# Moving the loop boundary of ScalarE and VectorE one place forward in a fused attention and FFN kernel

**Profile.** The page is one execution under the profiler, slowest core; times in us unless marked ns, Lnnn a source line. Parts: engine busy times, 40 slices in busy tenths (PEclk is TensorE's granted clock), DMA queues, the critical chain, the costliest instruction groups (busy, mean ns, idle before and its releaser), DMA issues.

```text
span 4933.6 us, 70260 instructions
## 1 busy us (share of the span) xinstructions
PE 4135.6 (84%) x17522; PEld 1484.2 (30%) x17522; DVE 3823.1 (77%) x4863; ACT 3729.7 (76%) x6655; POOL 2382.7 (48%) x3621
## 2 busy tenths in 40 slices
PE   3798788888888888888888888888888888888887
PEld 1233222332233233223323322322332232233234
DVE  7895487878878887887888788788878878888733
ACT  1221398888888888888888888888888888888841
POOL 6300005436544743654564374456437445643764
PEclk9898799999999999999999999999999999999988
DMA  5324323112121211222112121211312121121135
GB/s 208 137 119 174 94 48 64 35 27 44 26 46 27 36 37 25 48 52 43 30 31 39 27 46 27 39 35 28 70 27 46 27 36 37 24 46 27 21 146 200
DMA packets 128905, 283.43 MB, mean 57 GB/s; under 512 B 31089, under 2 KB 37745, under 8 KB 121713
## 3 DMA queue, kind: packets, MB, share of 16 engines
q1 hardware_dynamic: 128624, 280.95, 23.8%
HBM read 189.76 MB, written 91.10 MB: 57 GB/s over the span
## 4 chain that ended last, share of the span: by engine, by line
PE 31%; issue 21%; ACT 13%; DVE 12%; POOL 9%; ACTq 1%; DMA 1%; DVEq 1%; POOLq 0%; SPq 0%
PE bank L1506 7%; PE pv_ps L1538 7%; ACT max_ps L1223 7%; PE max_ps L1553 5%; ACT prob L1213 5%; PE s_ps L1524 5%; DVE neg_max L1293 4%; PE bank L1488 3%; POOL z L1116 3%; POOL z L1064 2%; DVE att L1331 2%; POOL tmp L1064 2%; PE bank L1480 1%; PE bank L1457 1%; POOL hid L1064 1%
## 5 line engine op out<-in xcount | busy, mean ns | idle before, releaser
L1293 DVE TENSOR_REDUCE neg_max<-max_ps 128x1 f32<-128x1024 f32 x1536 | 1866.3, 1218 | 467.2 <-PE max_ps L1553 452.3
L1213 ACT ACTIVATE prob<-s_ps 128x512 f32<-128x512 f32 x3072 | 1764.5, 623 | 466.4 <-PE s_ps L1524 457.1
L1223 ACT ACTIVATE max_ps<-max_ps,neg_max 128x1024 f32<-128x1024 f32 x1536 | 1710.0, 1113 | 123.6 <-DVE neg_max L1293 121.4
L1524 PE MATMUL s_ps<-q_st,k_st 99*128 99x512 bf16 x3072 | 1175.4, 392 | 88.0 <-ACT prob L1213 61.9
L1553 PE MATMUL max_ps<-k_st,q_st 96*128 96x512 bf16 x3072 | 952.9, 392 | 324.3 <-ACT max_ps L1223 299.9
L1538 PE MATMUL pv_ps<-prob,v_t 128*32 128x512 f32 x6144 | 851.7, 628 | 1.0 <-ACT prob L1213 1.0
L1116 POOL TENSOR_TENSOR z<-tmp 128x256 f32<-128x256 f32 x144 | 100.8, 728 | 1429.1 <-DVE tmp L1391 1427.2
L1524 PEld LDWEIGHTS s_ps<-q_st,k_st 99*128 99x128 bf16 x3072 | 298.9, 97 | 1137.1 <-ACT prob L1213 864.6
L1064 POOL TENSOR_TENSOR tmp<-hid 128x512 f32<-128x512 f32 (+1 forms) x288 | 336.6, 1225 | 599.1 <-ACT hid L1198 584.7
L1331 DVE SCALAR_TENSOR_TENSOR att<-v,w_pe,att 128x496 f32<-128x496 f32 (+3 forms) x768 | 588.7, 767 | 0.1
L1506 PE MATMUL bank<-z,w_fc 128*128 128x256 f32 (+3 forms) x2304 | 516.7, 359 | 46.5 <-DVE v L1359 24.7
(11 more groups left out here) (131 smaller groups left out, 3845.5 us busy)
## 6 DMA issues: line engine op xcount, KB each, us to landing
parts_scratch<-parts SPq DMA_DIRECT2D x48, 768.0 KB, 4.3
q_st<-parts_scratch SPq DMA_DIRECT2D x288, 128.0 KB, 6.8
k_st<-parts_scratch SPq DMA_DIRECT2D x288, 128.0 KB, 7.3
xa<-in_x SPq DMA_DIRECT2D x32, 1024.0 KB, 7.6
norm<-inv_scratch SPq DMA_DIRECT2D x384, 64.0 KB, 2.0
x_scratch<-xa SPq DMA_DIRECT2D x16, 1024.0 KB, 4.1
x<-x_scratch SPq DMA_DIRECT2D x12, 1024.0 KB, 5.6
fc_freq_scratch<-fc_f SPq DMA_DIRECT2D x3, 3072.0 KB, 9.8
```

What stands on the lines that cost most here:

```text
L1213: nc.scalar.activation(prob[c % 2][:, h, :], s_ps[i % 2][:], ACT.Exp).then_inc(prob_ready, 1)
L1223: nc.scalar.activation(max_ps[unit % 2][:], max_ps[unit % 2][:], ACT.Exp, bias=neg_max[:, odd, unit:unit + 1], accum_out=row_sum[:, odd, u ...
L1293: nc.vector.tensor_reduce(neg_max[:, odd, unit:unit + 1], max_ps[unit % 2][:], op=ALU.max, axis=AX.X, negate=True).then_inc(max_ready, 1)
L1524: nc.tensor.matmul(s_ps[i % 2][:], k_st[u][0:KS, h, P * m:P * m + P], q_st[u][0:KS, h, HALF * hf:HALF * hf + HALF], start=True, stop=True) ...
```

**Old kernel.**

| | before |
|---|---|
| median of 3 runs | 4941.92 us |
| profiled execution's own time | 4935.37 us |
| span in the profile | 4933.6 us |
| mean granted TensorE clock | 0.956 |
| TensorE matmul busy | 4135.6 us (84%) |
| VectorE busy | 3823.1 us (77%) |
| ScalarE busy | 3729.7 us (76%) |
| GpSimd busy | 2382.7 us (48%) |
| chain that ended last | PE 31%, issue 21%, ACT 13%, DVE 12%, POOL 9% |

**Task.**

```python
y = silu(conv1x1(gn(x), cv1_w))               # 256 channels
a, bf = y[:, :128], y[:, 128:]
for i in range(3):                            # layers, with weights of their own
    # attention: 4 heads, keys of 16, values of 32, 1024 positions,
    # plus a 3x3 depthwise convolution of v, then a projection
    bf = bf + attention(bf, qkv_w[i], proj_w[i], pe_w[i])
    # FFN: 128 -> 340, gelu, 4x4 windows: rfft2, times cw, irfft2, 340 -> 128
    bf = bf + fmffn(bf, fc1_w[i], fc1_b[i], cw[i], fc2_w[i], fc2_b[i])
out = x + silu(conv1x1(concat([a, bf]), cv2_w))
```

**Patch.**

`ACT_TURN` goes from 31 to 30 and `DVE_TURN` from 52 to 51. The order of the instructions on every engine and all waits stay as they are; only the point at which the two loops jump back is another. On VectorE the boundary moves from behind to in front of the read-out of the last FFN product (`fc2`, n = 3, at chunk 12, head 3, which is place 51), which waits for TensorE. On ScalarE it moves from behind to in front of place 30: the exponential of scores 30 and the sum that follows it.

```diff
 SUM_LAG = 2
 SPLIT_LAG = 2
 UNIT_LEAD = 8
-ACT_TURN, DVE_TURN = 31, 52
+ACT_TURN, DVE_TURN = 30, 51
```

**Outcome.** The edit saved 1.7% of the run time.

The kernel after takes 4856.55 us, the median of 4 runs (4854.47 to 4862.82), against 4940.51 us for the kernel before (4 runs, 4934.11 to 4947.36). The ratio is 0.9832, with a 95% interval of 0.9815 to 0.9849: 84 us less.

What follows compares the result with a forecast made beforehand. No single engine bounds the kernel: TensorE, VectorE and ScalarE pass two score buffers round a ring. 21 x (1.69 + 0.2) = 40 us, cut to 37 for later waits, gives 4905 us, range 4885 to 4930.

Steps and rivals of the forecast that it cites:

- the direction and the place: Whole kernel: faster by over 0.3%, chance 0.86, mainly from VectorE's jump behind the read-out of the last FFN product.
- That the jump fits under the wait: VectorE, ahead of the FFN read-out: a jump of about 2.6 us fits in its 5.76 us wait for TensorE.
- The value of VectorE's jump: Behind the FFN read-out: ScalarE's whole 1.69 us stall comes back in each loop, and TensorE's next scores that much earlier.
- The deduction for later waits: After the jumps: later waits swallow a little of the gain, TensorE being 84% busy; 40 us becomes 37 us.
- ScalarE's jump: Before exponential 31: its 1.07 us would lie in the 1.67 us wait for scores 30, worth about 0.2 us a loop.
- The alternative named in the prediction: Both boundaries: all of VectorE's 2.62 us and ScalarE's 1.07 us come back, 77 us, giving 4865 us; held unlikely.
- The count: Whole kernel: the gain per loop was multiplied by 21 loops.

**Why the prediction was wrong: the direction and the place were right, the size was less than half.**

**The main cause.** All of the gain comes from VectorE's jump leaving the path: with its boundary alone moved the kernel took 4856.66 us, as with both (4856.55), 80 us less than the kernel before (4937.02 us, 25 runs). The jump kept VectorE idle for 2.4 to 2.6 us right behind a read-out, with the next scores ready; in front of that read-out it lies under a wait of 5.76 us. It was a delay of VectorE, and a delay alone brings most of the time back: when useless operations of 2.33 us were put in the place where the jump had been, 64 of these 80 us were lost again, and with one of 1.17 us 35 us. The 16 us that the longer delay did not bring back stay open.

**That the jump fits under the wait** was right: the wait ahead of the read-out is 5.76 us in both traces.

**The value of VectorE's jump: the step that failed.** The prediction took from it ScalarE's stall, 1.69 us for each loop, 35 us in all. The measured value was 3.8 us for each of 20 jumps. ScalarE's stall is only what the lateness cost at the first engine it met, and the direct part of the gain was near it: when the two maxima were done, VectorE was 1.82 us ahead of its old schedule. But the lead did not stop there. Right behind them VectorE splits the row maxima, in 1.5 us instead of 1.9, and then its lead was 2.26 us; the rest came later. The two kernels with a useless operation show what VectorE's time costs there with all that follows from it: 1.25 and 1.35 us of run time for each microsecond. By that, 20 jumps of 2.4 to 2.6 us are an estimated 60 to 70 us. This price contains falls of TensorE's clock: with the delay of 1.17 us the clock fell in 18 of 20 pairs behind a wait of TensorE of 1.70 us, where it had waited 0.94 us without the delay, and in the traces the whole difference (25 us) is in longer matmuls.

**The deduction for later waits** had the wrong sign. The prediction took 3 us off because a busy TensorE would swallow part of the gain. The lead grew instead, from 2.3 us at 8 us behind the read-out to 3.4 at 30 and 5.1 at 38, and gave only part of it back. Two echoes were shown:
- TensorE's clock. Before, TensorE waited 1.9 us for ScalarE ahead of a projection product in 16 of 20 pairs, and in 13 of these the granted clock then fell to 0.50 (1.2 GHz) for about 3.4 us, so that the product took up to 2.08 us instead of 1.12. After, it waited 1.13 us and the clock never fell there. In the kernel before, with five needless products just ahead of that wait, the clock never fell there either and the time went down by 13 us (ratio 0.9976, 0.9967 to 0.9986). What all falls of the clock together cost is not settled: the 20 pairs had 188 us at half clock before, 157 us with the needless products and 123 us after. If the 13 us are the price of the 31 us less that the needless products brought, the change's 65 us less would be worth an estimated 27 us.
- GpSimd. VectorE's cast of 128x512 took 1.32 us before and 0.73 us after, when it came 2.7 us earlier among GpSimd's operations; the subtraction behind it 1.40 and 1.21. In the kernel before, with GpSimd's work held back by seven small additions, the cast again took 0.73 us, the clock did not fall at the projection product, and the kernel was 26 us faster, with VectorE's jump where it was. The Trainium skill, page "SBUF — State Buffer", section "Who interferes with whom", says that VectorE and GpSimd share one pair of ports, that between GpSimd and a cast in a two-port mode the one that issues first holds the pair for its whole instruction, that a VectorE operation with two SBUF inputs contends with GpSimd's reads, and that `tensor_reduce` never contends on this chip. The traces agree: the cast took 0.41 to 1.35 us for one and the same shape, the maximum 1.20 to 1.23 us always.

What is not settled is how the 80 us divide between VectorE's own lateness, such collisions and the clock: the kernels that moved one of them moved the others too.

**ScalarE's jump** was put at 0.2 us a loop, 4 us. Moved alone it gave nothing (ratio 1.0006, 0.9997 to 1.0016). The step that failed is its size: the idle time of 1.07 us was what stuck out, not what the jump took. It stood behind a sum of 1.28 us, and part of it may have run beside that; one place sooner the instruction ahead lasts only 0.60 us, and the wait of 1.67 us that was to hold the jump grew to between 2.0 and 2.5 us.

**The alternative named in the prediction**, that all of both idle times might come back, 77 us, was held unlikely. It came near the time by luck, not by its mechanism: nothing came back on ScalarE, and on VectorE more than the idle time (3.8 us a jump against 2.4 to 2.6).

**The count** of 21 was off by one. The body runs 21 times, so there are 20 jumps back; entering the loop cost nothing that the trace shows (the pair behind that read-out took 170.37 us before and 170.17 after). And two of the 20 pairs, those in which a new layer begins, gained 0.7 us and lost 0.4. There TensorE waits for the new weights of q and k, before and after, and only in the kernel after does the clock fall behind that wait; VectorE's lead goes from 2.3 to 0.7 us within 5 us. The timeline of TensorE in the first of them, before and after, with the window of 2 us from the kernel after:

```profile
1807.08 1.12 PE L1457 MATMUL bank<-state,w_qk 128*128 x2 [1.65 <-DMA w_qk<-in_qk_t]
```

```profile
1785.54 2.07 PE L1457 MATMUL bank<-state,w_qk 128*128 x2 [1.78 <-DMA w_qk<-in_qk_t]
```

```profile
1786.00:1788.00 2.00, 2.00 (x7) 0.22 (x8) 0.36 (x1) 0.00 (x0) 2.00 (x3) 0.50 1.05 122
```

**What to carry to other kernels.**

Let a loop begin right in front of the instruction with the longest wait, and look for one that is longer than the whole jump: here 5.76 us hid a jump that had shown as 2.6, and 1.67 us did not hide one that had shown as 1.07. Price an engine's delay by how it moves that engine in all that follows, not by the first stall that it causes elsewhere; a small delay put in on purpose measures it. Here a microsecond of VectorE was worth 1.25 to 1.35, falls of TensorE's clock included. And when three engines share buffers in a ring, look for what a shift will meet: the neighbour on the shared port, and a wait of TensorE behind which its clock falls.

**What the runs showed of the hardware that was not expected.**

- A jump back leaves ScalarE idle for 2.0 to 2.5 us behind an instruction of 0.60 us and 1.0 to 1.3 us behind one of 1.28 us, and VectorE for 2.4 to 2.6 us behind a copy of 0.69 us; in front of a wait of 5.76 us nothing of it is seen. The Trainium skill, page "Runtime: NRT & Kernel Launch", section "Instruction fetch mechanics", says that a taken branch out of the pages at hand must fetch its target by DMA before it goes on; a stall of this length is in keeping with that, but no run here tells a fetch from another cause.
- The granted clock fell after a wait of 1.9 us between busy stretches in 13 of 16 pairs of the kernel before, and in none of the 4 where the wait there was 1.0 to 1.1 us; nor did it fall there in the kernel after (1.13 us) or with needless products ahead of the wait (0.81 us). With VectorE's boundary alone moved it fell there in one pair of 20. With a delay of 1.17 us on VectorE it fell at an earlier place, behind a wait of 1.7 us, in 18 of 20. Why 3 of the 16 kept their clock stays open.
- Work that nobody needs shortened the run twice: five matmuls for each pair, ahead of a wait of TensorE, by 13 us, and seven additions that held back GpSimd by 26 us.
